# Splitting the first stack load by part and head, and reordering the scan units of a two-layer block

**Profile.** How to read it: one execution, slowest core, us unless ns; L and a number is a source line. 1 busy time by engine, 2 the same in 40 slices (tenths; PEclk the granted TensorE clock), 3 DMA queues, 4 the chain that set the end, 5 groups by cost and what they waited for, 6 DMA issues and landing times. The chain is left out here.

```text
span 365.9 us, 4505 instructions; the slowest of 8 cores (354.8 to 365.9 us)
## 1 busy us (share of the span) xinstructions
PE 266.0 (73%) x1461; PEld 152.0 (42%) x1461; DVE 237.6 (65%) x621; ACT 177.6 (49%) x373; POOL 158.1 (43%) x124
## 2 busy tenths in 40 slices
PE   6898658898999788779787999974953351285292
PEld 1787541133343333233225578863421110175181
DVE  0852608978868887583645929998193789797500
ACT  1132554037586467449772462532447688880020
POOL 6551008005999999990003000000023679994030
PEclk9999965569999999899999899995788555568568
DMA  5789579600004601603000000000100000000000
GB/s 166 236 229 227 148 183 309 123 0 0 4 0 87 102 2 54 220 1 121 0 2 0 0 2 0 3 0 0 29 0 1 0 1 0 2 0 1 1 0 22
DMA packets 13857, 20.81 MB, mean 57 GB/s; under 512 B 6025, under 2 KB 10809, under 8 KB 13314
## 3 DMA queue, kind: packets, MB, share of 16 engines
q1 hardware_dynamic: 12850, 19.13, 20.1%
q10 hardware_dynamic: 976, 1.33, 1.2%
HBM read 18.01 MB, written 2.50 MB: 56 GB/s over the span
## 5 line engine op out<-in xcount | busy, mean ns | idle before, releaser
L1366 DVE CUSTOM_DVE_ANT_0 psum<-psum,bias_q 128x640 f32<-128x640 f32 x80 | 64.8, 842 | 19.3 <-PE psum L240 19.1
L1475 ACT ACTIVATE arena<-psum 128x512 f32<-128x512 f32 x70 | 39.9, 600 | 24.5 <-DVE psum L1388 22.2
L240 PE MATMUL psum<-arena 114*128 114x512 bf16 (+1 forms) x160 | 41.7, 354 | 10.3 <-DMA arena<-qk_dram 3.7
L1388 DVE TENSOR_TENSOR psum<-psum,bias_q 128x256 f32<-128x256 f32 (+3 forms) x73 | 34.9, 497 | 13.7 <-PE psum L1309 12.9
L1587 POOL TENSOR_TENSOR bias_k<-bias_q,arena 128x512 f32<-128x512 f32 x26 | 32.1, 1262 | 17.2 <-ACT bias_q L1777 12.8
L1771 ACT ACTIVATE psum<-arena,a_rep 128x512 f32<-128x512 f32 (+1 forms) x64 | 31.8, 535 | 11.9 <-DVE late L1899 6.8
L1653 PE MATMUL psum<-arena,picks 96*128 96x128 bf16 (+1 forms) x59 | 15.5, 379 | 29.8 <-ACT bias_q L1777 16.2
L1309 PE MATMUL psum<-arena 114*128 114x512 bf16 (+3 forms) x80 | 27.5, 366 | 3.0 <-ACT bias_k L1475 1.9
L1899 DVE CUSTOM_DVE_ANT_0 psum<-psum,bias_k 128x512 f32<-128x512 f32 x32 | 21.9, 704 | 10.6 <-POOL bias_k L1587 5.8
L240 PEld LDWEIGHTS psum<-arena 114*128 114x128 bf16 x160 | 11.4, 103 | 37.6 <-DVE small L1366 18.9
L1330 PE MATMUL psum<-arena 128*32 128x512 f32 (+1 forms) x200 | 26.3, 495 | 0.5 <-ACT bias_k L1475 0.5
(11 more groups left out here) (209 smaller groups left out, 606.0 us busy)
## 6 DMA issues: line engine op xcount, KB each, us to landing
bias_q<-strip_dram SPq DMA_DIRECT2D x4, 768.0 KB, 9.1
arena<-qk_dram SPq DMA_DIRECT2D x16, 160.0 KB
arena<-in_x SPq DMA_DIRECT2D x4, 512.0 KB, 10.1
arena<-qk_dram SPq DMA_DIRECT2D x16, 80.0 KB
wfc<-in_wfc SPq DMA_DIRECT2D x1, 1024.0 KB, 18.8
wpj<-in_wpj SPq DMA_DIRECT2D x1, 1024.0 KB, 8.6
late<-in_wfc SPq DMA_DIRECT2D x1, 1024.0 KB, 7.6
late<-in_wpj SPq DMA_DIRECT2D x1, 1024.0 KB, 10.8
```

What stands on the lines that cost most here:

```text
L240: last = pe.matmul(out[:, a:min(a + 512, n)], lhsT, rhs[:, a:min(a + 512, n)], start=start, stop=stop)
L1366: dve.tensor_tensor_reduce(out=slot(e)[:, 0:L], in0=slot(e)[:, 0:L], in1=bias_q[:, w0:w0 + L], scale=1.0, scalar=LOWEST, op0=ALU.add, op1= ...
L1388: dve.tensor_tensor(ps, ps, left, ALU.add).then_inc(biased, 1)
L1475: act.activation(probs[k % 2 * per_kt + hh], slot(e)[:, 0:BANK], ACT.Exp).then_inc(exp_done, 1)
```

**Starting point.**

| what | value |
|---|---|
| median of 3 runs | 368.59 us (365.13 to 370.36) |
| the profiled execution, its own time | 367.62 us |
| its span on the slowest core, 5 | 365.9 us |
| spans of the odd (text) cores 1, 3, 5, 7 | 363.8, 362.0, 365.9, 361.9 us |
| spans of the even (image) cores 0, 2, 4, 6 | 359.1, 361.0, 360.2, 354.8 us |
| core 5, busy: PE, DVE, ACT, POOL | 266.0, 237.6, 177.6, 158.1 us |
| core 5, 295 to 315 us, busy: PE, DVE, ACT, POOL | 6.58, 17.62, 17.44, 19.71 us |
| core 5, 315 to 335 us, busy: PE, DVE, ACT, POOL | 11.38, 18.54, 13.43, 16.73 us |

**Reference program.**

```python
h = concat(einsum('bhid,oi,od->bho', x, weighted_sum, weight), txt)   # 512 image + 128 text tokens, 256 wide
h = h + attention(layernorm(h))    # 16 heads of 16, bias by relative position, softmax, projection
h = h + spiking_ffn(layernorm(h))  # relu squared, projection, 5 threshold steps
h = h + state_space(layernorm(h))
h = h + ternary_ffn(layernorm(h))

# state_space, channels d (256), states n (16):
xz = y @ W_in; x, z = split(xz); proj = x @ W_x; delta = softplus(proj[..., :256] @ W_dt + b_dt)
h_t = exp(delta_t * A) * h_(t-1) + delta_t * x_t * B_t     # a scan over the 640 tokens
y_t = sum_n h_t * C_t + x_t * D
out = (y * silu(z)) @ W_out + residual, then layernorm
```

**Modification.** In attention, the two units that the first group needs are split side by side, and each of their parts is stored by itself as soon as it exists. The first group's stack is loaded for heads 0 and 1 part by part, then for heads 2 and 3, and the maxima go over the first two heads before the last two. The values are projected into four banks instead of two, and the constant rows of slots 1 and 2 are loaded later. One turn of a tile is placed behind two query and key products.

In the state space stage, odd cores take the four text units of the first channel half between carried units of the second half; VectorE makes the scan input of seven carried units in the first half and four in the second, where it was three and three. Even cores compute the gate (z, its exponential and inverse) in the second channel half, in the bank that held C.

```diff
-            turn_next(NT - 2)
             pe.wait_ge(wqkv_ready, 1)
             pe.wait_ge(turned_out, FIRST_TILES)
             pe.wait_ge(reversed_out, FIRST_TILES)
-            for u in range(3):
+            for u in range(2):
                 query_key(u, 0)
+            turn_next(NT - 2)
+            query_key(2, 0)
             turn_next(NT - 1)
...
+    FIRST_HEADS = 2
+    by_pair = sorted(range(max_units), key=lambda i: (i % HG // FIRST_HEADS, i // HG, i % HG))
+    events, later = [("max", 0, i) for i in by_pair], []
...
+            b = i % V_BANKS
+            return pair[b // 2][:, b % 2 * 512:b % 2 * 512 + E]
+
+        V_BANKS = 4
...
-                    for blk, prt, n in STACK_RUNS[side]:
-                        first = ((side * KC + g * HG * DH // P) * 3 + prt) * P + g * HG % (P // DH)
-                        src = bass.AP(qk_dram.tensor, first * L, [[P // DH * L, n * DH], [1, HG * L]])
-                        sp.dma_start(stack[blk * DH:(blk + n) * DH, s, side, :, :]
-                                     .rearrange("p h t -> p (h t)"), src)\
-                          .then_inc(stack_in[s], 16)
-
+                    load_side(g, side)
+
+            def load_side(g, side, runs=None, heads=(0, HG), done=None):
+                s, (h0, h1) = g % SLOTS, heads
+                for blk, prt, n in runs or STACK_RUNS[side]:
+                    first = ((side * KC + g * HG * DH // P) * 3 + prt) * P + g * HG % (P // DH) + h0
+                    src = bass.AP(qk_dram.tensor, first * L, [[P // DH * L, n * DH], [1, (h1 - h0) * L]])
+                    sp.dma_start(stack[blk * DH:(blk + n) * DH, s, side, h0:h1, :]
+                                 .rearrange("p h t -> p (h t)"), src)\
+                      .then_inc(done or stack_in[s], 16)
+
+            def store_part(u, prt, done):
+                side, c = qk[u]
+                sp.wait_ge(done, u + 1)
+                sp.dma_start(qk_dram[side, c, prt], part[u][:, prt, :]).then_inc(part_out[prt], 16)
+
+            sp.wait_ge(mix["mixed"], NT - 1)
+            for prt, done in enumerate((high_done, mid_done, parts_done)):
+                for u in range(2):
+                    store_part(u, prt, done)
             sp.wait_ge(prep["far_out"], 16 * 4)
-            sp.wait_ge(mix["mixed"], NT - 1)
-            for g in range(SLOTS):
-                load_far(g)
-            store(0)
-            store(1)
-            for done in parts_out[0:2]:
-                sp.wait_ge(done, 16)
-            load(0)
+            load_far(0)
+            for last in range(3):
+                sp.wait_ge(part_out[last], 32)
+                for side in range(2):
+                    load_side(0, side, [run for run in STACK_RUNS[side] if run[1] + run[2] - 1 == last],
+                              (0, FIRST_HEADS))
+            for side in range(2):
+                load_side(0, side, heads=(FIRST_HEADS, HG), done=rest_in)
+            load_far(1)
             load(1)
+            load_far(2)
             store(2)
             store(3)
             sp.dma_start(prep["wpj2"][:, :, :], t["wpj2"]).then_inc(pj_in, 16)
             sp.wait_ge(mix["turned"], 2 * NT)
             sp.dma_start(prep["uT"], t["uT"]).then_inc(prep["rank_in"], 16)
-            for done in parts_out[2:4]:
-                sp.wait_ge(done, 16)
+            sp.wait_ge(late_out, 32)
             load(2)
...
-                if i == 0:
-                    pe.wait_ge(parts_done, 1)
-                if i >= 2:
-                    pe.wait_ge(v_out, i - 1)
+                if i % 2 == 0 and i < V_BANKS:
+                    pe.wait_ge(parts_done, i // 2 + 1)
+                if i >= V_BANKS:
+                    pe.wait_ge(v_out, i - V_BANKS + 1)
...
+                    if (g, i) == (0, FIRST_HEADS):
+                        pe.wait_ge(rest_in, 16 * (loads - 2))
...
-            for u in range(4):
-                dve.wait_ge(high_done, u + 1)
-                dve.tensor_tensor(rest[:, u % 2, :], pair[u][:, 0:L], part[u][:, 0, :],
-                                  ALU.subtract).then_inc(mid_in, 1)
-                dve.wait_ge(mid_done, u + 1)
-                dve.tensor_tensor(part[u][:, 2, :], rest[:, u % 2, :], part[u][:, 1, :],
-                                  ALU.subtract).then_inc(parts_done, 1)
+            for two in (0, 2):
+                for u in (two, two + 1):
+                    dve.wait_ge(high_done, u + 1)
+                    if two:
+                        dve.wait_ge(parts_done, u - 1)
+                    dve.tensor_tensor(rest[:, u % 2, :], pair[u][:, 0:L], part[u][:, 0, :],
+                                      ALU.subtract).then_inc(mid_in, 1)
+                for u in (two, two + 1):
+                    dve.wait_ge(mid_done, u + 1)
+                    dve.tensor_tensor(part[u][:, 2, :], rest[:, u % 2, :], part[u][:, 1, :],
+                                      ALU.subtract).then_inc(parts_done, 1)
...
+            for two in (0, 2):
+                for u in (two, two + 1):
+                    act.wait_ge(qk_full, u + 1)
+                    act.activation(part[u][:, 0, :], pair[u][:, 0:L], ACT.Copy).then_inc(high_done, 1)
+                for u in (two, two + 1):
+                    act.wait_ge(mid_in, u + 1)
+                    act.activation(part[u][:, 1, :], rest[:, u % 2, :], ACT.Copy).then_inc(mid_done, 1)
+                if two:
+                    take_value(0)
+            for i in range(1, NT):
+                take_value(i)
...
-    units = [(True, c, i) for c in range(KC) for i in range(NS)] if first_out else []
-    n_carried = len(units)
-    units += [(False, c, i) for c in range(KC) for i in range(len(packs))]
+    of_half = [[(False, c, i) for i in range(len(packs))] for c in range(KC)]
+    units = [*of_half[0], *of_half[1]]
+    if first_out:
+        handed_on = [[(True, c, i) for i in range(NS)] for c in range(KC)]
+        mixed = []
+        for i, unit in enumerate(handed_on[1]):
+            mixed.append(unit)
+            if i % 3 == 2 and i // 3 < len(packs):
+                mixed.append(of_half[0][i // 3])
+        units = [*handed_on[0], *mixed, *of_half[1]]
+    kept_units = [u for u, (carried, _, _) in enumerate(units) if not carried]
...
-        return i not in (0, 1, 8) if carried else i % 2 == (0 if first_out else 1)
+        carried, c, i = units[u]
+        if carried:
+            return i not in BY_DVE[c]
+        return i % 2 == (0 if first_out else 1)
+
+    BY_DVE = ((0, 1, 2, 3, 4, 6, 8), (0, 4, 8, 12))
...
+    def twin(u):
+        carried, c, i = units[u]
+        return units.index((carried, 1 - c, i))
+
+    rep_units = [u for u in range(len(units)) if units[u][1] == 0 or not pooled(u) or not pooled(twin(u))]
     copied = [u for u in rep_units if pooled(u)]
-    c_units = [u for u in range(n_carried, len(units)) if units[u][1] == 0]
+    c_units = [u for u in kept_units if units[u][1] == 0]
...
-                z0=3584, z1=3072 if first_out else 3584)
+                z0=3584 if first_out else 2560, z1=3072 if first_out else 2560)
     leading, following = (["u0", "bc", "x0", "x1"], ["u1"]) if first_out else (["u0", "bc", "x0", "u1"], [])
-    during = {8: "z0", 10: "z1"} if first_out else {1: "x1", 9: "z0", 14: "z1"}
-    X1_AT, Z_AT = 1, (12, 13) if first_out else (12, 17)
+    during = {8: "z0", 10: "z1"} if first_out else {0: "x1", 16: "z0", 23: "z1"}
+    X1_AT, Z_AT = 1, (12, 13) if first_out else (18, 25)
     EXP_AT, SOFTPLUS_AT, DX_AT = (1, 6, 8) if first_out else (2, 7, 9)
-    ONE_AT, INVERT_AT, SILU_AT = ((12, 13), (16, 17), (18, 19)) if first_out else ((11, 16), (14, 19), (13, 18))
+    ONE_AT, INVERT_AT, SILU_AT = ((12, 13), (16, 17), (18, 19)) if first_out else ((19, 26), (21, 28), (22, 29))
...
+                elif kind == "z0" and not first_out:
+                    pe.wait_ge(c_kept, len(c_units))
...
-                if u == n_carried + len(packs) + (1 if first_out else 5):
+                if u == kept_units[len(packs) - 1] + (4 if first_out else 15):
```

More of the change, by code:

```diff
@@ L962, in attention @@
     bproj, _ = area(slot_words, [E])
-    events, later = [("max", 0, i) for i in range(max_units)], []
+    FIRST_HEADS = 2
+    by_pair = sorted(range(max_units), key=lambda i: (i % HG // FIRST_HEADS, i // HG, i % HG))
+    events, later = [("max", 0, i) for i in by_pair], []
     for g in range(NG):
@@ L1048, in attention @@
     qk, qk_full, abs_done = mix["qk"], mix["qk_full"], mix["abs_done"]
-    with stage(signal, "attention", "high_done", "mid_in", "mid_done", "parts_done", "parts_out0",
-               "parts_out1", "parts_out2", "parts_out3", "v_full", "v_out", "extra_full", "extra_out", "ones_set", "stack_in0", "stack_in1", "stack_in2",
+    with stage(signal, "attention", "high_done", "mid_in", "mid_done", "parts_done", "rest_in", "high_out",
+               "mid_out", "low_out", "late_out", "v_full", "v_out", "extra_full", "extra_out", "ones_set", "stack_in0", "stack_in1", "stack_in2",
```

(70 more changed lines are left out.)

**Outcome.** New time over old: 0.9919, so faster.

The change made the kernel faster, by about a third of what was forecast. The median of 18 runs is 363.81 us (361.91 to 365.22) against 368.57 us (363.85 to 370.55). The ratio is 0.9919, 95% interval 0.9891 to 0.9946, which is 3.0 us.

What follows compares the result with a forecast made beforehand. It took two stretches where a core's whole order waits, attention's start and the scans, with image cores finishing earlier (360 against 366). Sum: 368.6 - 6 - 3 = 359.6; predicted 359.8 us, range 355.0 to 364.5.

Steps and rivals of the forecast that it cites:

- the start of attention: Stores and first stack load before the first maximum: parts leave early, first maximum near 49 us; gain 7 us, 6 carried.
- the scans of the text cores: Second channel half, GpSimd saturated and text units run apart: moving products to VectorE and overlapping text units nets 3 us.
- cap it at 48 us: Start of attention: V projections and the four splits end near 48 us and so limit the first maximum.
- only two short issues remain: Start of attention: after the change only the low parts, their landing and two short issues are left before the first maximum.
- the low part's landing: Start of attention: landing of a third of the bytes, estimated at 3 to 4 us against 6 us before.
- GpSimd loses five products: Text core scans: the change gives GpSimd five products fewer, about 6 us of its time.
- half of the text units are overlapped: Text core scans: half the text units, which ran apart with VectorE and GpSimd handing to each other, get overlapped.
- VectorE becomes nearly full: Text core scans: VectorE gets five more products of 0.69 us and is then itself nearly full.
- The row of nineteen products in 23.32 us: Scans, placed in the second channel half: GpSimd saturated for 23.32 us by nineteen products, VectorE's steps waiting for it.
- strongest way to end slower: In-order VectorE blocks behind late text scans, losing over 8 us, while attention's gain goes back to later loads: 371 us.
- Moving the gate to the second channel half: Image core scans: gate's projection stopped VectorE 3.17 us; moving it is worth some 3 us, but these cores finish earlier anyway.

**Why the prediction missed, and what held.**

The forecast was 359.8 us from 368.6 us: 6 us from the start of attention, 3 us from the scans of the text cores (the sum as written gives 359.6). Measured were 363.81 us and a ratio of 0.9919. The time lies in the stated range of 355.0 to 364.5 us, but the change of 3.0 us is a third of the 8.8 us forecast.

**The main cause of what was measured.** The time is set by the cores of the text tile. On them the start of attention gave 4 to 6 us, and the new order of the scan units took 1.5 us back (66.9 us instead of 65.3 us, mean of four cores). In the profile of the changed kernel the first decay of the scans started at 265.9 us instead of 271.9 us; in four more profiles, of kernels with the same start of attention, it started at 266.7 to 267.9 us, and the mean of the five is 4.7 us earlier. With the new start of attention alone and the old scans the ratio was 0.9899; with the new scans alone it was 1.0063.

**The start of attention: the size nearly held, two of its terms did not.** The claim was that storing each bf16 part as it appears, and loading two heads first, moves the first maximum by 7 us, of which 6 carry. On core 5 it moved from 56.61 to 48.89 us, on the mean of the text cores by 5.7 us (5.4 to 6.0 us over the five profiles with this start), and 4.7 us of it carried on the mean of those five, 6.0 us only in the changed kernel's own profile. The claim that the values and the splits would then cap it at 48 us was not right: the last value was copied by 45.2 us and TensorE stood 3.22 us waiting for the stack. Nor was it right that only two short issues remain behind the low part. The last store was issued by 41.44 us; the loads of the constant rows followed, then all eight loads of the two heads one behind the other from 42.49 to 46.11 us, 3.6 us of issuing, and TensorE started 1.9 us later. The loads' issues took as long as before. What went away is mainly the wait of about 5 us between the last store's issue (43.56 us) and the first load's (48.65 us), of which 1 us is left. That the sum still gave the first maximum near 49 us is in part luck: the low part's landing, put at 3 to 4 us, hid behind those issues (1.9 us from issue to landing for the stores of single parts). With all four heads loaded at once the first maximum was at 51.6 us, so 3.4 us come from the single parts and what was changed with them, and 2.3 us from the halving. The Trainium skill, "DMA: Bandwidth & Descriptors", section "Anatomy of one DMA — SWDGE (gpsimd) path", puts a fixed cost of about 2 us on one transfer, most of it until the write is confirmed; the trace agrees in size, with 2.1 us from issue to landing for the loads of 80 KB, which come from another queue than the page's fit.

**The scans of the text core: the step that failed.** It said that GpSimd loses five products, about 6 us, that half of the text units are overlapped, that VectorE becomes nearly full, and that 3 us remain. Three things in it were wrong.
1. The relief was put in the second channel half, and was not there. Of the five products four went away in the first half, which shortened from 31.7 to 29.6 us (first decay to the first reduction of the second half, mean of the text cores). In the second half it was twelve instead of thirteen, and with the text units put apart again its carried units took 16.1 us from the start of the first reduction to the end of the last, against 15.4 us in the kernel before. The row of nineteen products in 23.32 us, from which the step argued, holds six of the first half.
2. The overlap was counted as a gain, and was a loss of 3.5 us: with the text units apart, and all else as in the change but for the place of the first half's sum, the stage was 63.4 us instead of 66.9 us and the time 360.11 us, ratio 0.9777. Against the 65.3 us of the kernel before, the step's 3 us would have been 2 us without the overlap.
3. VectorE was not full: in the 27.10 us of the interleaved stretch on core 5 it was busy 21.62 us and GpSimd 22.79 us. Both engines worked as long in total as with the units apart (30.2 and 28.2 us), and waited for each other: VectorE 5.3 us instead of 1.6 us, GpSimd 5.4 us instead of 1.2 us. GpSimd's product by C of a text unit needs that unit's scans from VectorE; while it waits, the inputs of the next image units wait behind it, and VectorE then runs dry. The Trainium skill, "PSUM — Partial Sum Buffer", section "Engine vs sequencer instructions", has the queues of ScalarE, VectorE and GpSimd as strict FIFO; by that, such a wait can't be passed by a ready instruction, and the trace agrees, with 1.77 us idle in GpSimd ahead of that product at 318.08 us and its next inputs behind it.

The prediction's strongest way to end slower was close to this, but not the same: VectorE blocked behind text scans whose decays, copies and products come late, at over 8 us. Of VectorE's 5.3 us of waits for GpSimd only 1.0 us stood ahead of a text scan; 4.3 us stood ahead of the image units' reductions, whose inputs GpSimd made late, and the loss was 3.5 us. That mixing the text units in costs the 3.5 us is shown; how much of it is the place of the product by C is only partly shown: with the product one unit later the interleaved stretch fell from 27.2 to 25.4 us, but the text units behind it rose from 10.0 to 11.4 us. What sets the rest (the ring of four inputs, the three banks of decays on which ScalarE waited 7.2 us for VectorE) was not separated.

**The image core.** Moving the gate to the second channel half was put at 3 us and said not to be seen. It was 9.4 us (scan stage 77.4 to 68.0 us, mean of four), and the waits on core 4 show where it came from: not just VectorE's waits for TensorE's B rows behind the gate's matmuls fell (3.5 to 2.4 us), but those for ScalarE's steps of the gate went (3.9 and 1.5 us, neither is listed after), and those for ScalarE's decays fell (4.4 to 1.9 us). These cores now end at 344.7 us against 358.6 us, so it is indeed not seen.

**What to carry to other kernels.**

Two engines that hand work back and forth in fixed orders are not sped up by mixing in a second kind of unit because their busy sums have room. Follow, for each engine, which instruction stands behind the one that has to wait: here the same work took 37.3 us mixed and 33.6 us apart. When work is taken off a full engine, count it in the stretch in which that engine is full, not over the stage. At a round trip through memory, store the pieces that exist early, and load first only what the first consumers read. Count the issues of the loads too: here eight of them, at about 0.45 us each, all stayed in the chain behind the last store.

**What the hardware showed beyond that.**

A 128x128 product of VectorE (the last step of the first channel half's sum) was on core 5 0.34 us long in the changed kernel, 0.55 us with the units apart, 1.28 us with the product by C later, and 1.46 us before. It ended 0.15 to 0.16 us after the end of a GpSimd product each time; here with the product by C later, VectorE and then GpSimd on core 5, in order of time:

```profile
320.11 1.28 DVE L1932 TENSOR_TENSOR arena<-arena 128x128 f32<-128x128 f32 x1
```

```profile
318.74 2.49 POOL L1642 TENSOR_TENSOR bias_k<-bias_q,arena 128x512 f32<-128x512 f32 x2
```

320.11 + 1.28 is 321.39 us, and 318.74 + 2.49 is 321.23 us. The eight profiles have 32 text cores, and on 31 of them this product ended 0.14 to 0.16 us after the end of a GpSimd product, whether it was 0.34 or 1.47 us long (on the other it was 0.29 us long and ended 0.21 us after one). That VectorE's product could not end while GpSimd's ran is what this suggests; no run takes GpSimd's product away, so it is not shown.

The kernel before also spread more between runs (6.7 us from lowest to highest against 3.3 us). In its one profile the first maximum of the text cores started anywhere from 53.6 to 56.6 us, after the change from 48.8 to 50.0 us. That the one causes the other was not tried.

How much of an earlier first maximum arrives at the scans goes with the granted clock. From the first maximum to the last exponential of attention a text core took 134.7 to 135.1 us where the granted clock of that stretch was 0.87, and 132.3 to 133.8 us where it was 0.89 or 0.90 (one of 134.8 us aside). From there to the first decay it took 84.8 to 85.0 us at 0.86, and 83.1 to 83.5 us at 0.88 to 0.92 (one of 81.7 us aside). In attention the lower value was granted on 9 of the 20 text cores in the five profiles with the full new start, on all four with four heads loaded at once, and on none of the eight with the old start. That the earlier start brings it about is not shown.
